# Decoder layer on one core: the first group's q and k projected by chunks, the second batch's x loaded in two parts, and two banks for the flips of y

### What is the reference?

```python
qkv = einsum('bsd,od->bso', x, w_qkv) + b_qkv
scores = einsum('bqhd,bkhd->bhqk', q, k) / sqrt(32) + alibi          # causal
att = softmax(scores) @ v
x = layernorm(x + att @ w_out.T + b_out)
x = layernorm(x + xattn(x, ctx_4096))
x = layernorm(x + ffn(x))
```

### Which lines change?

Weights of unit 0's q and k are loaded, split and used in four chunks (1, 1, 2 and 4 of the 8 blocks); x blocks 0 to 3 are loaded through ScalarE's queue. The low parts of these chunks are all made on GpSimd (that of q was VectorE's). For blocks 0 to 3 TensorE does q and k of one block together, then the rest of q, the rest of k, and v into a third bank (`o_ps`). Three matmuls on zeros precede all. Of the second batch's x, blocks 8 to 11 are loaded and split in step 0, and blocks 12 to 15 are loaded in step 1 and split in steps 2 and 3. In the dense stage `y_ps` gets a second bank, a flip waits for the addition before the last one, and the first additions stand between the splits of the attention's output.

```diff
-    SPLITS = {0: ((), (), (8, 9), (10, 11, 12, 13)), 1: ((), (), (), (14, 15))}
+    SPLITS = {0: ((8, 9), (), (), (10, 11)), 2: ((), (12,), (13,), ()), 3: ((), (14,), (15,), ())}
+    FIRST_CHUNKS = ((0, 1), (1, 2), (2, 4), (4, 8))
 # sync
-        load_w(0, Q)
-        for n in range(XR):
-            load_x(n)
-        load_w(0, K)
-        load_w(0, V)
+        for k, (first, end) in enumerate(FIRST_CHUNKS):
+            for kind in (Q, K):
+                sp.dma_start(w_raw[:, kind, first:end, :].rearrange("p c n -> p (c n)"),
+                             dram["wqkv"][kind, :, first * P:end * P]).then_inc(w_first_in[k], 16)
         for n in range(XR, C):
             load_x(n)
+        load_w(0, V)
+        sp.dma_start(qkv_bias[:, :], dram["qkv_bias"]).then_inc(consts_in, 16)
         sp.dma_start(consts[:, :], dram["consts"]).then_inc(consts_in, 16)
-        sp.dma_start(qkv_bias[:, :], dram["qkv_bias"]).then_inc(consts_in, 16)
         load_w(1, Q)
-        for n in range(C, C + XR):
-            load_x(n)
+        load_x(C)
+        load_x(C + 1)
         load_w(1, K)
+        load_x(C + 2)
+        load_x(C + 3)
...
+            if isinstance(s, int) and s == 1:
+                for n in range(C + XR, B * C):
+                    load_x(n)
             if works(s, 1):
                 load_w(s + 1, V)
-            if isinstance(s, int) and s == 0:
-                load_x(C + XR)
-                load_x(C + XR + 1)
...
-            if isinstance(s, int) and s == 0:
-                for n in range(C + XR + 2, B * C):
-                    load_x(n)
 # gpsimd
-        split_w(0, K)
+        for n in range(2 * len(FIRST_CHUNKS)):
+            first, end = FIRST_CHUNKS[n // 2]
+            pool.wait_ge(w_first_hi, n + 1)
+            nc.gpsimd.tensor_tensor(w_half[LO][:, n % 2, first:end, :], w_raw[:, n % 2, first:end, :],
+                                    w_half[HI][:, n % 2, first:end, :].bitcast(fp32), ALU.subtract
+                                    ).then_inc(w_done if end == C else w_first_lo, 1)
         split_w(0, V)
 # scalar
+        for n in range(XR):
+            act.dma_start(x_raw[:, n, :], dram["x_t"][0, n, :, :]).then_inc(x_in[n], 16)
...
-        split_w(0, Q)
-        for n in range(XR):
-            split_x(n)
-        split_w(0, K)
-        for n in range(XR, C):
-            split_x(n)
+        for k, (first, end) in enumerate(FIRST_CHUNKS):
+            for n in range(first, end):
+                split_x(n)
+                if n == first:
+                    act.wait_ge(w_first_in[k], 32)
+                    for kind in (Q, K):
+                        nc.scalar.activation(w_half[HI][:, kind, first:end, :], w_raw[:, kind, first:end, :],
+                                             ACT.Copy).then_inc(w_first_hi, 1)
...
-                    nc.scalar.activation(v_t[:, :], proj[1 - par][:, :], ACT.Identity,
+                    source = o_ps if isinstance(s, int) and s == 1 else proj[1 - par]
+                    nc.scalar.activation(v_t[:, :], source[:, :], ACT.Identity,
 # vector
-        dve.wait_ge(w_hi_done, 1)
-        nc.vector.tensor_tensor(w_half[LO][:, Q, :, :], w_raw[:, Q, :, :],
-                                w_half[HI][:, Q, :, :].bitcast(fp32), ALU.subtract).then_inc(w_done, 1)
+        nc.vector.memset(att_t[:, :], 0.0).then_inc(warm_done, 1)
 # tensor
+        def project_first():
+            last_first = FIRST_CHUNKS[-1][0]
+            for c in range(last_first):
+                pe.wait_ge(x_done, c + 1)
+                for k, (first, end) in enumerate(FIRST_CHUNKS):
+                    if c == first:
+                        pe.wait_ge(w_first_lo, 2 * (k + 1))
+                products_of(Q, proj[0], c)
+                products_of(K, proj[1], c)
+            for kind, target in ((Q, proj[0]), (K, proj[1]), (V, o_ps)):
+                pe.wait_ge(w_done, kind + 1)
+                for c in range(0 if kind == V else last_first, C):
+                    pe.wait_ge(x_done, c + 1)
+                    last = products_of(kind, target, c)
+                last.then_inc(proj_done, 1)
...
+        pe.wait_ge(warm_done, 1)
+        for n in range(WARM):
+            nc.tensor.matmul(misc[:, :], att_t[:, 0:P], att_t[:, :], start=True, stop=True)
 # dense
-    y_ps = banks[4]
+    y_ps = [banks[4], banks[5]]
...
-        for n in range(AR):
-            split_a(n)
-        for n in range(3):
+        split_a(0)
+        split_a(1)
+        add_y(0, 0, 0)
+        split_a(2)
+        add_y(0, 1, 1)
+        split_a(3)
+        add_y(0, 2, 2)
+        split_a(AR)
+        add_y(0, 3, 3)
+        split_a(AR + 1)
+        add_y(0, 4, 4)
+        split_a(AR + 2)
+        add_y(0, 5, 5)
+        split_a(AR + 3)
+        for n in range(EARLY, C):
             add_y(0, n, n)
...
-            wait(pe, y_added, w)
+            wait(pe, y_added, w - 1)
```

More of the change, by code:

```diff
@@ L37 @@
 EARLY = 6
+WARM = 3
 MB = F // P
@@ L136, in attention @@
     w_in = [sem(f"w_in{k}") for k in range(3)]
+    w_first_in = [sem(f"w_first_in{k}") for k in range(4)]
+    w_first_hi = sem("w_first_hi")
+    w_first_lo = sem("w_first_lo")
+    warm_done = sem("warm_done")
     w_hi_done = sem("w_hi_done")
@@ L285, in split_w @@
         def split_w(u, kind):
-            pool.wait_ge(w_hi_done, u * 3 + kind + 1)
+            pool.wait_ge(w_hi_done, u * 3 + kind - 1)
             nc.gpsimd.tensor_tensor(w_half[LO][:, kind, :, :], w_raw[:, kind, :, :],
@@ L337, in split_w @@
         def split_w(u, kind):
-            act.wait_ge(w_in[kind], u * 16 + 16)
+            act.wait_ge(w_in[kind], u * 16 + (16 if kind == V else 0))
             wait(act, proj_done, (u - 1) * 3 + kind + 1)
@@ L587, in tensor, with products_of @@
     def tensor(pe):
+        def products_of(kind, target, c):
+            for n, (a, b) in enumerate(PAIRS):
+                last = nc.tensor.matmul(target[:, :], w_half[a][:, kind, c, :], x_half[b][:, 0, c, :],
+                                        start=(c == 0 and n == 0), stop=(c == C - 1 and n == 2))
+            return last
+        def project_first():
[13 more added lines that the diff above has]
+                last.then_inc(proj_done, 1)
         def project(s, par, batch, products):
@@ L602, in project @@
                         wait(pe, (qk_done, v_t_done)[kind], (s * 2, s)[kind])
-                    if kind == Q and not (isinstance(s, int) and s == 0):
+                    if kind == Q:
                         pe.wait_ge(x_done, 3 * C if early is not False and early >= 0 else (batch + 1) * C)
-                if isinstance(s, int) and s == 0 and kind == Q and pair == 0:
-                    pe.wait_ge(x_done, c + 1)
                 last = nc.tensor.matmul(proj[(par + kind) % 2][:, :], w_half[a][:, kind, c, :],
@@ L632, in step @@
         def step(s, par, batch):
+            if isinstance(s, int) and s == 0:
+                project_first()
+                return
             done = 0
@@ L971, in add_y @@
             cols = resid[:, b * TB:b * TB + TB, resid_cols(n)]
-            nc.vector.tensor_tensor(cols, y_ps[:, :].rearrange("p (t c) -> p t c", t=TB), cols, ALU.add).then_inc(y_added, 1)
+            nc.vector.tensor_tensor(cols, y_ps[w % 2][:, :].rearrange("p (t c) -> p t c", t=TB), cols, ALU.add).then_inc(y_added, 1)
         def block_lo(q, n, p):
@@ L1026, in vector @@
         nc.vector.memset(ones[:, :], 1.0).then_inc(ones_done, 1)
[L1027 to L1034, removed]
         for n in range(C):
@@ L1094, in flip_y @@
                 pe.wait_ge(y_done, w - EARLY + 1)
-            wait(pe, y_added, w)
+            wait(pe, y_added, w - 1)
             for t in range(TB):
                 source = y_early[:, w, P * t:P * t + P] if early else y_t[:, p, P * t:P * t + P]
-                last = nc.tensor.transpose(y_ps[:, P * t:P * t + P], source, ident)
+                last = nc.tensor.transpose(y_ps[p][:, P * t:P * t + P], source, ident)
             last.then_inc(y_flipped, 1)
```

### What does the profiler show before the change?

How to read it: one execution, slowest core, us unless ns; L and a number is a source line. 1 busy time by engine, 2 the same in 40 slices (tenths; PEclk the granted TensorE clock), 3 DMA queues, 4 the chain that set the end, 5 groups by cost and what they waited for, 6 DMA issues and landing times.

```text
span 1528.0 us, 24293 instructions
## 1 busy us (share of the span) xinstructions
PE 1506.2 (99%) x8336; PEld 1103.9 (72%) x8336; DVE 667.6 (44%) x1435; ACT 663.7 (43%) x1367; POOL 350.7 (23%) x250
## 2 busy tenths in 40 slices
PE   7999999999999999999999999999999999999998
PEld 5788888888887788888888885544468844444786
DVE  5767777777774638722233564321210042121012
ACT  5677777787885333223235432311123322111332
POOL 5455455454662333444100000000000000000000
PEclk9999999999999999999999999999999999999999
DMA  8456465464663423232233331222222314222122
GB/s 268 130 145 168 106 159 150 124 172 116 175 192 128 162 83 97 83 124 96 83 97 87 87 89 56 83 82 70 82 59 72 90 56 151 69 82 82 49 76 97
DMA packets 67511, 167.12 MB, mean 109 GB/s; under 512 B 9968, under 2 KB 9968, under 8 KB 67440
## 3 DMA queue, kind: packets, MB, share of 16 engines
q1 hardware_dynamic: 67440, 166.18, 36.9%
HBM read 124.19 MB, written 8.39 MB: 87 GB/s over the span
## 4 chain that ended last, share of the span: by engine, by line
PE 96%; DVE 1%; ACT 1%; issue 1%; DMA 0%; POOL 0%; DVEq 0%; POOLq 0%
PE bank L1673 25%; PE bank L608 19%; PE bank L1084 15%; PE bank L1717 12%; PE bank L1384 11%; PE bank L629 5%; PE bank L693 3%; PE bank L619 3%; PE bank L1729 1%; PE bank L1402 0%; PE bank L658 0%; PE bank L1098 0%; PE bank L671 0%; PE bank L1106 0%; ACT probs L429 0%
## 5 line engine op out<-in xcount | busy, mean ns | idle before, releaser
L1673 PE MATMUL bank<-x2t_hi,gu 128*128 128x512 f16 x896 | 339.6, 379 | 0.0
L1673 PE MATMUL bank<-x2t_lo,gu 128*128 128x512 f16 x896 | 339.6, 379 | 0.0
L608 PE MATMUL bank<-t_hi,w_hi 128*128 128x512 f32 x432 | 185.3, 429 | 8.1 <-DVE t_lo L484 8.1
L608 PE MATMUL bank<-t_lo,w_hi 128*128 128x512 f32 x432 | 171.0, 396 | 0.0
L608 PE MATMUL bank<-t_hi,w_lo 128*128 128x512 f32 x432 | 170.4, 394 | 0.0
L287 POOL TENSOR_TENSOR w_lo<-w_raw,w_hi 128x1024 fp32r<-128x1024 f32 x53 | 127.8, 2412 | 169.0 <-ACT w_hi L341 169.0
L1673 PEld LDWEIGHTS bank<-x2t_hi,gu 128*128 128x128 f16 x896 | 87.7, 98 | 105.5 <-issue 0.5
L1673 PEld LDWEIGHTS bank<-x2t_lo,gu 128*128 128x128 f16 x896 | 87.7, 98 | 105.0
L1717 PE MATMUL bank<-wd,h_hi 128*128 128x512 f32 x416 | 162.2, 390 | 0.0
L1717 PE MATMUL bank<-wd,h_lo 128*128 128x512 f32 x416 | 161.9, 389 | 0.0
L1583 DVE SCALAR_TENSOR_TENSOR gated<-bank,gated 128x512 f32<-128x512 f32 x56 | 38.7, 692 | 245.4 <-PE bank L1673 245.4
(11 more groups left out here) (147 smaller groups left out, 2532.4 us busy)
## 6 DMA issues: line engine op xcount, KB each, us to landing
stack<-qk SPq DMA_DIRECT2D x256, 128.0 KB, 2.4
gu<-in_gate_up SPq DMA_DIRECT2D x56, 512.0 KB, 3.5
w_raw<-in_wqkv SPq DMA_DIRECT2D x48, 512.0 KB, 4.8
dw_raw<-in_dense SPq DMA_DIRECT2D x42, 512.0 KB, 3.4
ctx_raw<-in_ctx SPq DMA_DIRECT2D x64, 256.0 KB, 2.7
wd_raw<-in_down SPq DMA_DIRECT2D x56, 256.0 KB, 2.7
x_raw<-in_x_t SPq DMA_DIRECT2D x16, 256.0 KB, 4.2
att_t_scratch<-att_t SPq DMA_DIRECT2D x16, 256.0 KB, 5.0
```

Of the source, the lines that this page charges most:

```text
L608: last = nc.tensor.matmul(proj[(par + kind) % 2][:, :], w_half[a][:, kind, c, :], x_half[b][:, batch, c, :], start=(n % (3 * C) == 0), sto ...
L1673: last = nc.tensor.matmul(bank[:, :], gu[:, p, g, c, :], x2t_half[half][:, b, c, :], start=(c == 0 and half == HI), stop=(c == C - 1 and h ...
```

### How long did it take before?

| | before |
|---|---|
| time, median of 3 runs | 1531.86 us (1531.54 to 1532.88) |
| the profiled execution's own time | 1529.79 us |
| its span in the profile | 1528.0 us |
| TensorE matmul busy | 1506.2 us (99%) |
| TensorE weight load busy | 1103.9 us (72%) |
| VectorE busy | 667.6 us (44%) |
| ScalarE busy | 663.7 us (43%) |
| GpSimd busy | 350.7 us (23%) |
| share of TensorE in the chain that ended last | 96% |

### What was predicted before the run?

The prediction took TensorE, busy for 99% of the span, to bound the kernel. Its terms, 3.3 + 2.6 + 2.2 = 8.1 us off 1531.86, gave 1523.8 us, between 1520.0 and 1528.0.

### Did it help?

Run time stayed within half a per cent, down by 0.19%.

| | before | after |
|---|---|---|
| time, median of 22 runs each | 1532.25 us (1530.44 to 1533.31) | 1529.12 us (1527.66 to 1530.62) |
| ratio after / before | | 0.9981, 95% interval 0.9974 to 0.9987 |
| the profiled execution's own time | 1529.79 us | 1530.62 us |
| its span in the profile | 1528.0 us | 1528.8 us |
| TensorE matmul busy | 1506.2 us | 1511.6 us |

The change takes 3.1 us off, 0.19%, where 8.1 us were forecast. The two traces alone say the opposite (0.8 us longer): the profiled execution of before was faster than all 22 timed ones beside it, that of after the slowest of its 22. So sums are taken from medians here, and the traces show where the time lies.

A forecast was written before the change was run, and what follows sets the result against it.

The forecast's parts named there:

- the opening: Start of the kernel: x on a second queue beside the first weight chunks brings first scores near 26.4 us; 3.3 us gained.
- the first heads: First heads' scores: four x splits move to later groups, so TensorE's idle 1.42 and 1.99 us shrink; 2.6 of 3.41 us gained.
- the output projection: Dense stage: two y banks and additions between the splits remove most of TensorE's 2.32 us wait; 2.2 us gained.
- way to the other side: Blocks 8 and 9 land late, stack transfers start 4 us later, four moved splits each open a wait; about 1536 us; slower 0.03.
- The sum passed on whole: After the three places: all later work is bound by TensorE and should pass on the whole 8.1 us.

The follow-up runs named there:

- the deferral undone: The changed kernel with x blocks 12 to 15 loaded and split in steps 0 and 1, as in the kernel before: 1526.74 us, ratio to before 0.9966.
- the attention part alone: The changed kernel with the dense stage of the kernel before (one y bank, old order of splits and additions): 1533.81 us, ratio to before 1.0003.

### Why was the prediction wrong: right in its direction, and 5 us too large?

The sum was 3.3 us for the opening, 2.6 us for the first heads and 2.2 us for the output projection, 8.1 us in all; 3.1 us came (1532.25 to 1529.12 us, ratio 0.9981), 1.1 us outside the range. Adding the parts one at a time: the dense stage's part alone gains 3.5 us (1532.37 to 1528.84), the new opening 2.1 us more (to 1526.74), and putting off the splits of x blocks 12 to 15 loses 2.4 us (to 1529.12). That the direction came out right is owed to the dense stage: without its part the kernel stands at a ratio of 1.0003 (0.9994 to 1.0012) to before.

**The first heads: the failed step, and the main cause.** The prediction took the splits of x blocks 12 to 15 off the first two steps, counted 2.6 of 3.41 us of waits as gained, and put no price in its sum on their new places in steps 2 and 3. The move came to 2.4 us lost, 5.0 us from the forecast. The waits did go: the traces before and after come 2.7 us apart over the end of step 1. But at each new place VectorE waits 2.57 us for ScalarE, which makes the high part only behind the four exponentials of the head before, and the next head's row maxima, which TensorE needs, queue behind it. TensorE, without an idle moment from 60 to 120 us before, loses 3.1 us in each of the two steps, 1.55 us a split. With VectorE's four splits moved to the end of their heads and nothing else changed, the kernel took 1521.80 us, 7.3 us less; that is the cause shown, on the same work and the same loads.

The Trainium skill, page "PSUM — Partial Sum Buffer", section "Engine vs sequencer instructions", says that the queues of ScalarE, VectorE and GpSimd are strictly first in, first out. The trace agrees: in the first of the four places TensorE had begun the head's scores at 61.09 us, VectorE stood idle for the split until 62.90 us, and the maxima ran only at 64.85 us.

The prediction had this mechanism in its way to the other side, at a price of 1.99 us a split, and gave a slower kernel a chance of 3%. The trace of the kernel before already showed the price: of the splits there, one pair stood at the start of a head, at the end of step 1, where VectorE waited 2.88 us for ScalarE (timeline of DVE) and TensorE then idled 1.99 us.

```profile
50.69 2.16 DVE L484 TENSOR_TENSOR t_lo<-x_raw,t_hi 128x512 fp32r<-128x512 f32 x2 [2.88 <-ACT t_hi L345]
```

**The opening: right in kind, too large.** The first scores were forecast at 26.4 us, from 13.9 us of products (60 of them) after the last weight chunk at 12.4 us (these two make 26.3 us, and a gain nearer 3.5 than 3.3 us against the 29.82 us that it started from). That chunk's part for q was ready at 12.2 us, but TensorE still had products of the chunk before to do: with the deferral undone, 72 products ran without a gap from 10.49 us to the first scores at 26.98 us (29.65 us before). Behind them the row maxima waited: VectorE spent 7.57 us on four splits of x ahead of them, as it had before (7.59 us), and TensorE, now earlier, idled 2.16 us, where it had idled 1.42 us. The opening is worth 2.1 us by medians, not 3.3.

In the profiled execution of the whole change the first scores came as late as 29.63 us, because the splits of blocks 8 and 9 now stood ahead of q's eviction (its way out of PSUM), block 8 landed at 19.64 us, the stack transfers began at 23.02 us, and TensorE waited 1.14 us for them and 1.18 us for the next group's weights. That was this execution, the slowest of 22: two others with the same opening had the first scores at 27.15 and 27.96 us, without a wait for the transfers. With the two splits put behind the evictions the time stayed at 1529.07 us.

**The output projection: right, too small.** The wait of 2.32 us for the one y bank is gone, as counted. The part was worth 3.5 us alone. The traces account for 2.2 us as the wait itself. For the other 1.3 us the sum had no term. Behind such a wait the granted clock fell to 0.50 for 3.4 us in one trace; by the starts of the same instructions against the trace of the kernel before, which has no fall, such a fall cost 1.1 us and 1.6 us in two traces where it came behind another wait. With the attention part alone, whose trace has this wait and no other above 1.5 us, 7 of 11 executions had the lower mean granted clock of 0.998; at those prices that makes 0.7 to 1.0 us, an estimate. The rest stays open.

**The sum passed on whole.** That held: from 145 to 480 us and from 530 us to the end the traces before and after keep their distance within 0.3 us.

### What carries over to other kernels?

A piece of work that is moved off a stalled stretch is priced at its new place too: look at what the engine has queued behind it, and whether its input is ready when its turn comes. Two engines that share a split need the second part placed where the first is done, at the end of a head and not at its start; here that was worth 7.3 us at no cost. And a single trace of each kernel can differ by more than the change: compare the granted clock of both over the same stretch, and when their first transfers land, before reading a sum from them.

### What did the runs show of the hardware?

A wait of TensorE of 2.0 to 2.3 us can cost more than itself: in four traces the granted clock fell to 0.50 (1.2 GHz) for 3.4 us 0.2 to 1.8 us behind one, and matmuls of 512 columns began 0.43 us apart and not 0.23; in the first trace of before two such waits were followed by no fall. The Trainium skill, page "TensorE: Matmul & The Clock Gate", section "Part 1: The HAM clock gate (the "warmup" mystery)", says that the number of slow matmuls at the start of one and the same kernel differs from run to run. The runs here show the like for falls in the middle of a kernel: in one set of runs 18 of 22 executions of the kernel before had a mean granted clock of 0.998 or less, and the others 0.999.

A split of x on VectorE (128x512) takes 0.68 to 0.69 us alone; the two of blocks 10 and 11 took 3.89 us together while GpSimd was subtracting weights (2.37 us) and writing a bias (1.49 us).
